# Two ways to get sums with features on partitions, in a two-layer graph kernel

### What is the reference?

```python
# layer 0: attention with 8 heads of 16 features
score = K[src] * Q[dst] / jnp.sqrt(jnp.float32(dh)) * Eh
score = jnp.exp(jnp.clip(score.sum(-1, keepdims=True), -5.0, 5.0))
msg = V[src] * score
wV = jax.ops.segment_sum(msg, dst, num_segments=N)      # 128 features of a node
Z = jax.ops.segment_sum(score, dst, num_segments=N)     # 8 weights of a node
h_attn = (wV / (Z + ATTN_EPS)).reshape(N, D)
...
# layer 1: one weight per edge, softmax over a destination's edges
e = jax.nn.leaky_relu(a_src[src] + a_dst[dst], NEG_SLOPE)
m = jax.ops.segment_max(e, dst, num_segments=N)
e = jnp.exp(e - m[dst])
denom = jax.ops.segment_sum(e, dst, num_segments=N)
alpha = e / (denom[dst] + SM_EPS)
out = jax.ops.segment_sum(alpha[:, None] * xl[src], dst, num_segments=N) + bias_gat
```

### Which lines change?

In layer 0 the operands of the sums are exchanged: the gathered values are the stationary operand and the one-hot matrix is the moving one, so that the sums come with the 128 features on partitions. The eight weights are summed by a second series of four matmuls, into rows 0 to 7 of the next 64 columns. ScalarE's copy and the two transposes are gone, and with them a buffer in SBUF and one in PSUM; VectorE adds straight from the sums' PSUM. In layer 1 the transpose of the maxima becomes an ordinary float32 matmul with the identity as the moving operand.

```diff
-        ps_sum = ps("ps_sum", [P, 2, CE // 2])
-        ps_turn = ps("ps_turn", [P, 2, CE])
+        ps_sum = ps("ps_sum", [P, 2, CE])
...
-            lead(pe, [spread, summed, turned], LEAD)
+            lead(pe, [spread, summed], LEAD)
...
             def sum_up(c, u):
                 b = u % 2
                 pe.wait_ge(hot_ready, c + 1)
                 pe.wait_ge(valued, c + 1)
-                pe.wait_ge(sums_out, c - 1 + LEAD)
+                pe.wait_ge(added, c - 1 + LEAD)
                 for k in range(K):
-                    mm = nc.tensor.matmul(ps_sum[0:W, b, 0:D + H], hot[:, u % 4, k], kv[:, u, k, D:ROW0],
+                    nc.tensor.matmul(ps_sum[:, b, 0:W], kv[:, u, k, D:2 * D], hot[:, u % 4, k], start=(k == 0), stop=(k == K - 1))
+                for k in range(K):
+                    mm = nc.tensor.matmul(ps_sum[0:H, b, W:2 * W], kv[:, u, k, 2 * D:ROW0], hot[:, u % 4, k],
                                           start=(k == 0), stop=(k == K - 1))
                 mm.then_inc(summed, 1)
-
-            def turn_sums(c, u):
-                b = u % 2
-                pe.wait_ge(sums_out, c + 1 + LEAD)
-                pe.wait_ge(added, c - 1 + LEAD)
-                alone(pe, m["passed"])
-                nc.tensor.transpose(ps_turn[:, b, 0:W], sums[:, b, 0:D], m["ident"][0:W, 0:W])
-                nc.tensor.transpose(ps_turn[0:H, b, W:2 * W], sums[:, b, D:D + H], m["ident"][0:W, 0:W]).then_inc(turned, 1)
...
                     spread_out(c + 2, (u + 2) % U)
-                turn_sums(c, u)
...
-            def keep_sums(c, u):
-                b = u % 2
-                act.wait_ge(summed, c + 1 + LEAD)
-                act.wait_ge(turned, c - 1 + LEAD)
-                nc.scalar.copy(sums[:, b], ps_sum[0:W, b, 0:D + H]).then_inc(sums_out, 1)
-
...
-                keep_sums(c, u)
...
-            do(nc.vector.memset(ps_turn[:, :, 0:2 * W], 0.0))
+            do(nc.vector.memset(ps_sum[:, :, 0:2 * W], 0.0))
...
-                dve.wait_ge(turned, c + 1 + LEAD)
+                dve.wait_ge(summed, c + 1 + LEAD)
                 dve.wait_ge(added, c + LEAD)
-                nc.vector.tensor_tensor(window, window, ps_turn[:, b, 0:2 * W].rearrange("p (a w) -> p a w", w=W),
+                nc.vector.tensor_tensor(window, window, ps_sum[:, b, 0:2 * W].rearrange("p (a w) -> p a w", w=W),
                                         ALU.add).then_inc(added, 1)
...
-                nc.tensor.transpose(ps_top[0:W, u % 2, 0:P], top[:, u % 2], m["ident"][:]).then_inc(turned, 1)
+                nc.tensor.matmul(ps_top[0:W, u % 2, 0:P], top[:, u % 2], m["ident"][:], start=True, stop=True).then_inc(turned, 1)
```

More of the change, by code:

```diff
@@ L269, in edges0 @@
         hot_ready, hott_ready = sem("hot_ready"), sem("hott_ready")
-        sums_out, turned = sem("sums_out"), sem("sums_turned")
         spread, gated, scored = sem("spread"), sem("gated"), sem("scored")
@@ L283, in edges0 @@
         score = sb("score", [P, 2, K * H])
-        sums = sb("sums", [W, 2, D + H])
         ps_pair = ps("ps_pair", [P, 2, 2, CE])
@@ L469, in _ @@
             act.dma_start(m["vec"][:], vectors).then_inc(weights_in, 16)
-            lead(act, [sums_out], LEAD)
             for g in range(NG):
```

### What does the profiler show before the change?

One profiled execution on the slowest core, in us unless ns is written; L12 is line 12 of the kernel. 1 busy time (PEld: TensorE's weight loads), 2 busy tenths in 40 slices (PEclk: granted clock), 3 DMA queues, 4 the chain that ended last, 5 costly groups with the idle time before them and its releaser, 6 DMA issues. The chain is left out here.

```text
span 4909.9 us, 75654 instructions
## 1 busy us (share of the span) xinstructions
PE 3426.4 (70%) x17379; PEld 2846.4 (58%) x17380; DVE 3231.3 (66%) x8776; ACT 1147.9 (23%) x4197; POOL 3365.9 (69%) x3413
## 2 busy tenths in 40 slices
PE   6877887777777778885185666666666666666662
PEld 5766666666666667774144555555555555555531
DVE  1877777777777777775665666666666666666665
ACT  3110000000000000000162333333333333333334
POOL 3677777777777777774317777777777777777702
PEclk9888888888888888777595555555555555555575
DMA  7666656666666666665422222222222222222213
GB/s 277 183 187 183 177 177 181 181 183 181 180 185 182 180 183 180 179 183 176 59 95 61 61 60 61 60 61 61 60 62 61 60 61 60 61 60 61 60 66 103
DMA packets 379108, 600.25 MB, mean 122 GB/s; under 512 B 151768, under 2 KB 204122, under 8 KB 377571
## 3 DMA queue, kind: packets, MB, share of 16 engines
q0 software_dynamic: 132880, 330.18, 25.5%
q1 hardware_dynamic: 244796, 259.34, 18.5%
q10 hardware_dynamic: 1392, 10.30, 0.9%
HBM read 558.13 MB, written 41.35 MB: 122 GB/s over the span
## 5 line engine op out<-in xcount | busy, mean ns | idle before, releaser
L384 POOL DMA_INDIRECT kv_g<-kv_table,idx x1661 | 1671.7, 1006 | 567.8 <-issue 496.6
L1078 POOL DMA_INDIRECT xg<-xl_table,idx x1661 | 1587.5, 956 | 526.0 <-issue 501.0
L442 PE MATMUL ps_sum<-kv_g,hot 128*64 128x136 f32 x3328 | 593.0, 334 | 438.7 <-issue 438.5
L1107 PE MATMUL ps_sum<-pw,xg 128*128 128x64 f32 x3328 | 819.1, 428 | 83.5 <-DVE pws L1217 78.4
L1107 PEld LDWEIGHTS ps_sum<-pw,xg 128*128 128x128 f32 x3328 | 740.9, 328 | 205.2 <-DVE pws L1217 205.2
L442 PEld LDWEIGHTS ps_sum<-kv_g,hot 128*64 128x64 f32 x3328 | 470.1, 164 | 505.3 <-issue 498.3
L1175 DVE SCALAR_TENSOR_TENSOR ps_lg<-raw 128x256 f32<-128x256 f32 x416 | 186.5, 448 | 714.1 <-ACT raw L1147 714.1
L429 PE MATMUL ps_pair<-w,eat 128*128 128x128 f32 x3328 | 600.3, 335 | 3.9 <-issue 3.9
L1096 PE MATMUL ps_tops<-ident,top 128*64 128x128 f32 x416 | 165.0, 397 | 621.7 <-DVE top L1189 616.8
L1147 ACT ACTIVATE raw<-adw,xg 128x64 f32<-128x64 f32 x1664 | 441.3, 336 | 616.0 <-DMA xg<-xl_table,idx 615.9
L429 PEld LDWEIGHTS ps_pair<-w,eat 128*128 128x128 f32 x3328 | 511.7, 235 | 106.7 <-issue 87.4
(11 more groups left out here) (142 smaller groups left out, 4452.3 us busy)
## 6 DMA issues: line engine op xcount, KB each, us to landing
eat<-in_edges SPq DMA_DIRECT2D x416, 256.0 KB
local<-local_table SPq DMA_DIRECT2D x416, 128.0 KB, 3.6
kv_g<-kv_table,idx POOLq DMA_INDIRECT x1661
xg<-xl_table,idx POOLq DMA_INDIRECT x1661, 2.6
qw<-q_table SPq DMA_DIRECT2D x416, 32.0 KB
adw<-ad_row SPq DMA_DIRECT2D x416, 32.0 KB, 3.7
kv_table<-kv_out SPq DMA_DIRECT2D x25, 512.0 KB, 2.7
xl_table<-xl SPq DMA_DIRECT2D x25, 264.0 KB
```

Of the source, the lines that this page charges most:

```text
L384: nc.gpsimd.indirect_dma_start(out=kv[:, u, k, 0:2 * D], out_offset=None, in_=m["kv_table"], in_offset=bass.IndirectOffsetOnAxis(ap=idx[:, ...
L442: mm = nc.tensor.matmul(ps_sum[0:W, b, 0:D + H], hot[:, u % 4, k], kv[:, u, k, D:ROW0], start=(k == 0), stop=(k == K - 1))
L1078: nc.gpsimd.indirect_dma_start(out=xg[:, u, k], out_offset=None, in_=m["xl_table"], in_offset=bass.IndirectOffsetOnAxis(ap=idx[:, u // B, ...
L1107: nc.tensor.matmul(ps_sum[:, b, 0:W], xg[:, u, k, 0:D], pw[:, b, k], start=(k == 0), stop=(k == K - 1))
```

### What were the times without the change?

| | us |
|---|---|
| median of 3 runs | 4909.19 |
| lowest, highest | 4902.12, 4928.28 |
| the profiled execution, its time | 4911.65 |
| its span | 4909.9 |
| TensorE (PE) busy | 3426.4 (70%) |
| VectorE (DVE) busy | 3231.3 (66%) |
| ScalarE (ACT) busy | 1147.9 (23%) |
| GpSimd (POOL) busy | 3365.9 (69%) |

### What was predicted before the run?

The prediction took GpSimd's gathers to bound both edge loops, with all added TensorE work hidden. Its terms summed to a microsecond or two off layer 0's last chunk, no change: 4905 us, between 4880 and 4940.

### What happened to the run time?

The changed kernel takes 5141.24 us (median of 10 runs) against 4926.04 us (10 runs). The change makes the kernel slower by some 4.3%.

The account below looks back on a forecast made before the run.

Parts of the forecast that it names:

- The gathers set the pace of both loops before: Both edge loops: GpSimd's gathers set the pace, 5.26 us a chunk in layer 0, about 5.07 in layer 1.
- The copy, the transposes and VectorE's wait that the change removes lie off the path: Layer 0: the removed ScalarE copy, two small transposes and VectorE's wait (118.5 us in all) lie off the path.
- Layer 1's second pass stays hidden: Layer 1: the transpose, one pass of 397 ns, becomes two; some 0.4 us more per chunk stays hidden.
- TensorE needs about 4.5 us of a chunk, at most 5.25, and so stays under the 5.26 us of the gathers: Layer 0: TensorE's 32 instructions per chunk, before 26, take about 4.5 us, upper bound 5.25, under the gathers' 5.26.
- The way to the other side that the prediction named: Layer 0: narrow matmuls lower TensorE's clock to 0.7, TensorE becomes the limit, 0.3 us lost per chunk, 5035 us; slower 0.13.

### Why was the prediction wrong?

- **The gathers set the pace of both loops before: right.** With the values' matmuls moving 128 columns instead of 64 the changed kernel took the time of before (4919.77 us against 4916.56, ratio 1.0000, 0.9989 to 1.0011), though TensorE was busy 1484.83 us of 1800 in layer 0's loop instead of 1425.39. While TensorE keeps up, its work is free.
- **The copy, the transposes and VectorE's wait that the change removes lie off the path: right.** ScalarE lost 110 us of work and VectorE its wait ahead of the addition, and in that same variant, where the loss is taken away, none of it is gained.
- **Layer 1's second pass stays hidden: right.** With the transpose of layer 1 as an ordinary matmul, and nothing else changed, the kernel took 4919.53 us against 4916.56 (ratio 1.0004).
- **TensorE needs about 4.5 us of a chunk, at most 5.25, and so stays under the 5.26 us of the gathers: this step failed.** It scaled the busy time by the count of instructions at a granted clock of 0.81, as if that clock were given. The work was sized about right: the same 4.5 us at the clock that was measured, 0.63, would be 5.8 us (an estimate, 4.5 times 0.81 over 0.63), and a chunk took 5.83. What was wrong is the clock, and the use of its average. 0.81 is a mean of two levels, and at the lower one, 1.2 GHz, a chunk is longer than the gathers in either kernel: 6.23 us before and 6.86 after. Before, TensorE fell behind for a few chunks (in the low stretch shown, from 633 to about 655 us) and the clock rose; the loop was held to the gathers by how soon the clock came back. After the change it stayed at 1.2 GHz for up to some 340 us on end (1035 to 1376 us) with TensorE never idle.
- **The main cause of the loss is these long stretches at 1.2 GHz, in which TensorE takes the place of the gathers as the limit of layer 0's loop.** The mean clock in the loop fell from 0.82 to 0.63, the chunk grew from 5.26 to 5.83 us, and layer 0's loop lasted 232.5 us longer, of the 236 us between the spans. More work wasn't it: with the values' matmuls moving 128 columns the clock was 0.89 and the loss gone, although a chunk at 1.2 GHz took 6.97 us; with one further 64-column matmul per chunk the clock was 0.81 and the changed kernel took 4938.32 us, although such a chunk took 7.29 us.
- **Why the clock stays low is shown in part.** The exchange gave the values' matmuls 64 moving columns where the sums before moved 136, and widening just these to 128 brought the clock back. With the eight weights' sums left out, so that this narrow series alone was left of the sums and TensorE had fewer instructions than in the kernel before, the clock was 0.50 for 1800 us without a break and the kernel took 5136.02 us. But the further narrow matmul left the series as it was and brought the clock back too. So the narrow series isn't enough by itself; how it acts together with the length of the chunk and the other matmuls in it stays open, since every one of these variants changed the length along with the mix.
- **The way to the other side that the prediction named was this one, priced too low.** It let the clock fall to 0.7 and lose 0.3 us a chunk, 5035 us; the clock fell to 0.63 and the chunk lost 0.56 us. The prediction gave slower a chance of 0.13, with 0.76 us of slack between 4.5 and 5.26 us; but that is slack by an average over two levels, and at the lower level there was none.

The Trainium skill's page "TensorE: Matmul & The Clock Gate" says in its section "What's actually happening" that "the default state is throttled, and activity releases the throttle". The trace agrees on the fall: the clock was low again when TensorE resumed after 3.71 us without work. On the rise this case differs: with the eight weights' sums left out TensorE was busy for 1800.00 of 1800 us and stood at 0.50 throughout, so being busy wasn't enough.

### What carries over to other kernels?

Where TensorE's clock is a mean between two levels, work out its time per step at the lower level as well, and compare that with the pace of the real limit: if it is longer, the kernel lives by how soon the clock rises, and a change of operand shapes can break that without adding much work. Exchanging stationary and moving operands isn't neutral: look at how many columns the moving side has left, and if they are few, try a wider moving operand with columns that nobody reads. In this case that gave back the whole loss; a useless narrow matmul gave back nearly as much, so try more than one variant and read the clock of each. A busy share near 100% with a clock of 0.50 is the sign to look for.

### What did the runs show of the hardware that was not expected?

- TensorE can be busy without a gap for 1800 us and be granted 1.2 GHz throughout (in the variant without the eight weights' sums, which has only matmuls of 128 moving columns and the narrow series in the loop).
- At 1.2 GHz a series of eight instructions with 128 columns of weight takes 1.90 us when it moves 64 columns (438.54 to 440.44 us in the changed kernel's timeline) and 2.00 us when it moves 128 (919.71 to 921.71 us in that of the variant with 128): half the moving columns saved 0.10 us of a chunk, and the mean clock of the loop was 0.63 with them and 0.89 without.
- 0.43 us of useless matmul per chunk (7.29 instead of 6.86 us at 1.2 GHz) made the changed kernel some 4% faster.
- In the changed kernel the six rises shown, each at the end of a long low stretch, came at the same place of a chunk, inside the queries' matmuls, 147 to 430 us apart. The one rise shown of each faster variant came close to it (the queries' matmuls took 1.45 and 1.42 us in it, for 1.49); rises after short low stretches came elsewhere.
